# A kernel's beginning rearranged: queries, low-rank products and the query store

**Profiler page.** How to read it: one execution, slowest core, us unless ns; L and a number is a source line. 1 busy time by engine, 2 the same in 40 slices (tenths; PEclk the granted TensorE clock), 3 DMA queues, 4 the chain that set the end, 5 groups by cost and what they waited for, 6 DMA issues and landing times.

```text
span 921.1 us, 18147 instructions
## 1 busy us (share of the span) xinstructions
PE 845.7 (92%) x6736; PEld 721.1 (78%) x6736; DVE 647.1 (70%) x1272; ACT 532.1 (58%) x889; POOL 473.5 (51%) x544
## 2 busy tenths in 40 slices
PE   5893899999999999989999999999986699779997
PEld 4782888888898888869888988888865587657786
DVE  5773468767877777667677778677798726976555
ACT  2464666666666666566666666666776255742222
POOL 5452339576765753567496667424233432347225
PEclk9996899999999999989999999999999899979999
DMA  9839886877788495558777776862661125004301
GB/s 303 188 122 313 251 226 186 229 204 234 216 230 239 145 233 146 172 164 226 227 204 219 217 213 185 243 169 47 155 203 47 47 92 183 2 1 153 122 1 47
DMA packets 81996, 156.71 MB, mean 170 GB/s; under 512 B 13042, under 2 KB 21234, under 8 KB 81778
## 3 DMA queue, kind: packets, MB, share of 16 engines
q1 hardware_dynamic: 78452, 149.25, 56.8%
q10 hardware_dynamic: 3456, 6.29, 1.9%
HBM read 83.15 MB, written 22.02 MB: 114 GB/s over the span
## 4 chain that ended last, share of the span: by engine, by line
PE 71%; DVE 12%; POOL 5%; DMA 4%; issue 4%; ACT 2%; SPq 2%; ACTq 0%; POOLq 0%; DVEq 0%
PE ps L733 10%; PE ps L721 6%; PE ps L702 6%; PE ps L703 6%; PE ps L704 6%; PE ps L692 6%; PE ps L694 5%; PE ps L693 5%; PE ps L751 4%; PE ps L752 3%; DMA craw<-in_ctxT 2%; DVE sm L1206 2%; DVE ptlo L1217 2%; PE ps L797 2%; PE ps L798 2%
## 5 line engine op out<-in xcount | busy, mean ns | idle before, releaser
L954 ACT CAST pthi<-ps 128x512 f16<-128x512 f32 x256 | 150.2, 587 | 184.6 <-PE ps L733 184.0
L515 POOL TENSOR_TENSOR clo<-craw,chi 128x512 fp32r<-128x512 f32 x124 | 162.4, 1332 | 127.4 <-DVE chi L1104 124.2
L1217 DVE TENSOR_TENSOR ptlo<-ps,pthi 128x512 f16<-128x512 f32 x256 | 173.7, 683 | 5.6 <-ACT pthi L954 5.4
L733 PE MATMUL ps<-ident,sm 128*128 128x128 f32 x1024 | 159.3, 278 | 15.7 <-DVE ptlo L1217 12.7
L702 PE MATMUL ps<-whi,chi 128*128 128x256 f32 x512 | 155.8, 304 | 6.5 <-DVE rest L1192 3.9
L948 ACT ACTIVATE sm<-sm,nb 128x1024 f32<-128x1024 f32 x128 | 147.8, 1155 | 0.2
L733 PEld LDWEIGHTS ps<-ident,sm 128*128 128x128 f32 x1024 | 117.4, 141 | 37.1 <-DVE ptlo L1217 7.5
L703 PE MATMUL ps<-whi,clo 128*128 128x256 f32 x512 | 146.4, 286 | 0.0
L704 PE MATMUL ps<-wlo,chi 128*128 128x256 f32 x512 | 146.2, 286 | 0.0
L692 PE MATMUL ps<-chi,whi 128*128 128x512 f32 x256 | 112.7, 440 | 8.8 <-DVE clo L1140 8.6
L1186 DVE SCALAR_TENSOR_TENSOR kparts<-ps,b_k,kparts 128x512 fp32r<-128x512 f32 x64 | 48.0, 750 | 87.4 <-ACT kparts L910 87.3
(11 more groups left out here) (172 smaller groups left out, 1857.0 us busy)
## 6 DMA issues: line engine op xcount, KB each, us to landing
kst<-kparts SPq DMA_DIRECT2D x384, 128.0 KB, 3.4
craw<-in_ctxT SPq DMA_DIRECT2D x128, 256.0 KB, 4.3
lora_scratch<-x_sb ACTq DMA_DIRECT2D x24, 256.0 KB, 4.7
x_sb<-in_fqT SPq DMA_DIRECT2D x24, 256.0 KB, 2.9
x_sb<-in_fsT SPq DMA_DIRECT2D x24, 256.0 KB, 3.5
x_sb<-lora_scratch SPq DMA_DIRECT2D x24, 256.0 KB, 4.6
w_scratch<-f_hi SPq DMA_DIRECT2D x24, 256.0 KB, 2.2
w_scratch<-x_sb SPq DMA_DIRECT2D x24, 256.0 KB, 2.7
```

What stands on the lines that cost most here:

```text
L515: nc.gpsimd.tensor_tensor(clo[:, g % 2, k], craw[:, g % 2, k], chi[:, g % 2, k].bitcast(F32), ALU.subtract).then_inc(s_c_lo, 1)
L733: mm = nc.tensor.transpose(ps[:, 4 + n % TB, ksl(y)], sm[:, h % 2, ksl(4 * t + y)], ident[:])
L954: nc.scalar.copy(pthi[:, n % PTR], ps[:, 4 + n % TB].rearrange("p (y q) -> p y q", y=4)).then_inc(pt_hi, 1)
L1217: nc.vector.tensor_tensor(ptlo[:, n % PTR], ps[:, 4 + n % TB].rearrange("p (y q) -> p y q", y=4), pthi[:, n % PTR], ALU.subtract).then_inc ...
```

**Timings so far.**

- time, median of 3 runs: 927.14 us (927.0 to 928.62)
- the profiled execution: 922.82 us, span 921.1 us, mean granted TensorE clock 0.972
- busy, share of the span: TensorE 92%, VectorE 70%, ScalarE 58%, GpSimd 51%
- chain that ended last: TensorE 71%, VectorE 12%, GpSimd 5%, DMA 4%, issue 4%
- first ten slices of 40 (23 us each), TensorE busy in tenths: 5 8 9 3 8 9 9 9 9 9
- low-rank store, 24 issues of 256 KB: 4.7 us from issue to landing, median

**Reference program.**

```python
# x: (4, 128, 512); ctx: (4, 2048, 512); mask: (1, 1, 128, 2048)
x = x + cross_attention(layernorm(x), ctx, ctx, mask)   # 16 heads of 32, weights Wq, Wk, Wv, Wo with biases
x = x + self_attention(layernorm(x))                    # causal, 16 heads, then a layernorm and Wo
h = layernorm(x)
for blk in range(3):                                    # weights: 4-bit levels, a scale for each group of 16
    y = gelu(layernorm(qlora(h, 2 * blk)))
    h = qlora(y, 2 * blk + 1) + h
x = x + h
# qlora(x, i) = x @ W_i.T + bias_i + (x @ la_i.T) @ lb_i.T
```

**Modification.**

- The four query products come one a step from step -17 on (before: one every second step from -20 on). The layernorm of the tokens is cut into parts at steps -27 to -20: VectorE's moments in two halves, the reciprocal root on GpSimd in 14 chained operations on all four batches at once, the normed tokens in two halves.
- The low-rank products come two a step from step -13 on (before: three in two steps from -17 on); ScalarE copies and stores the even ones, VectorE copies the odd ones and SyncE stores them.
- The queries of the first batch are stored ahead of the others, under a semaphore of their own, and the first query stack waits for that store alone. It is issued at step -10 (before -7). VectorE's first masking, which writes over the stored queries, waits for the rest.
- The loads of the mask and of the low-rank factors come later (step -22), the mask's bias too (step -11). The high part of the first value weights is made by ScalarE.

```diff
-LSTEP = [2 * j // 3 - 17 for j in range(NW)]
-QSTEP = -20
+LSTEP = [j // 2 - 13 for j in range(NW)]
+QSTEP = -17
...
-                for part in range(2):
-                    sp.dma_start(q_store[:, part], qparts[:, part].bitcast(F32)).then_inc(q_out, 16)
+                for signal, tokens in ((q_out0, slice(0, P)), (q_out, slice(P, B * P))):
+                    for part in range(2):
+                        sp.dma_start(q_store[:, part, :, tokens], qparts[:, part, :, tokens].bitcast(F32)).then_inc(signal, 16)
...
+            def lora_store(j):
+                sp.wait_ge(l_ev[1], j // 2 + 1)
+                sp.dma_start(l_dram[j], x_sb[:, j % 4]).then_inc(l_out[j % 4], 16)
...
-                if n == -NG + 3:
+                if n == chunk_step(2) + 1:
                     load_lora()
-                if n == QSTEP + 9:
+                    sp.dma_start(mraw[:], mask).then_inc(s_m, 16)
+                if n == QSTEP + 5:
                     store_queries()
-                if n == QSTEP + 13:
-                    sp.wait_ge(q_out, 32)
+                if n == QSTEP + 7:
+                    sp.wait_ge(q_out0, 32)
                     stack_queries(0)
...
-                                made = max(made, QSTEP + 9 + 2 * h + half)
+                                made = max(made, QSTEP + 6 + 3 * min(h, KSLOTS - 1) + half)
...
-                    if n == max(QSTEP + 14, 16 * (q - 1) - 7):
+                    if n == max(QSTEP + 8, 16 * (q - 1) - 7):
+                        if q == 2:
+                            sp.wait_ge(q_out, 32)
                         stack_queries(q)
                 for j in range(NW):
+                    if j % 2 == 1 and n == LSTEP[j] + 2:
+                        lora_store(j)
...
+            def tokens_rstd():                      # GpSimd
+                ...
+                pool.wait_ge(s_mv, B)
+                chained(nc.gpsimd.tensor_scalar(nh[:], mv[:, :, 1], LN_EPS, -0.5, ALU.add, ALU.mult))
+                chained(nc.gpsimd.tensor_scalar(rs[:].bitcast(I32), nh[:].bitcast(I32), -0.5, RGUESS, ALU.mult, ALU.add))
+                for _ in range(3):
+                    chained(nc.gpsimd.tensor_tensor(rt[:], rs[:], rs[:], ALU.mult))
+                    chained(nc.gpsimd.tensor_tensor(rt[:], rt[:], nh[:], ALU.mult))
+                    chained(nc.gpsimd.tensor_scalar(rt[:], rt[:], 1.5, None, ALU.add))
+                    chained(nc.gpsimd.tensor_tensor(rs[:], rs[:], rt[:], ALU.mult))
...
-                wait(pe, l_ev, j - 3)
+                wait(pe, l_ev[j % 2], j // 2 - 1)
...
-                    if n == QSTEP + 2 * m:
+                    if n == QSTEP + m:
                         queries(m)
...
+            act.wait_ge(s_w[1], 16)
+            nc.scalar.copy(whi[:, 1], wraw[:, 1]).then_inc(s_w_hi1, 1)
...
-                for j in range(NW):
+                for j in range(0, NW, 2):           # ScalarE
                     if n - 1 == LSTEP[j]:
                         lora_copy(j)
...
+                if p == 0:                          # VectorE, mask_half
+                    dve.wait_ge(q_out, 32)
...
+            def lora_copy(j):                       # VectorE
+                dve.wait_ge(l_mm, j + 1)
+                wait(dve, l_out[j % 4], 16 * (j // 4))
+                nc.vector.tensor_copy(x_sb[:, j % 4], ps[:, 4 + j % 4]).then_inc(l_ev[1], 1)
...
-                if n == QSTEP - 7:
-                    token_statistics()
-                if n == QSTEP - 6:
-                    rstd(mark, lambda value: dve.wait_ge(s_vec, value), range(B))
-                    tokens_normed()
+                if n in (QSTEP - 10, QSTEP - 9):
+                    token_statistics([2 * (n - QSTEP + 10), 2 * (n - QSTEP + 10) + 1])
+                if n in (QSTEP - 4, QSTEP - 3):
+                    tokens_normed([2 * (n - QSTEP + 4), 2 * (n - QSTEP + 4) + 1])
                 if n == QSTEP - 1:
                     tokens_low()
-                if n == QSTEP:
+                if n == QSTEP + 6:
                     mask_bias()
...
+                for j in range(1, NW, 2):
+                    if n - 1 == LSTEP[j]:
+                        lora_copy(j)
```

More of the change, by code:

```diff
@@ L260, in build @@
         s_x2, s_bo = sem("x_loaded_again"), sem("out_bias_loaded")
-        q_out = sem("q_stored")
+        q_out0, q_out = sem("first_batch_q_stored"), sem("q_stored")
+        s_w_hi1, s_mv, r_step = sem("first_v_weights_hi"), sem("token_moments"), sem("token_rstd_steps")
         s_w_hi, s_w_lo = sem("kv_weights_hi"), sem("kv_weights_lo")
@@ L304, in build @@
         w_lora, w_lh, w_ls = sem("lora_loaded"), sem("lora_hi"), sem("lora_stacked")
-        l_mm, l_ev = sem("lora_product"), sem("lora_product_copied")
+        l_mm, l_ev = sem("lora_product"), [sem("lora_product_copied_even"), sem("lora_product_copied_odd")]
         l_out = [sem("lora_product_stored%d" % n) for n in range(4)]
@@ L352, in _ @@
             sp.dma_start(be_f[:], f_beta).then_inc(s_cst, 16)
-            sp.dma_start(mraw[:], mask).then_inc(s_m, 16)
             def load_lora():
@@ L506, in kv_weights_lo @@
             def kv_weights_lo(a):
-                pool.wait_ge(s_w_hi, 2 + a + 1)
+                pool.wait_ge(s_w_hi, 1 + a + 1)
                 nc.gpsimd.tensor_tensor(wlo[:, a], wraw1[:, a], whi[:, a].bitcast(F32), ALU.subtract).then_inc(s_w_lo, 1)
@@ L547, in _, with chained @@
             ctx_lo(1)
+            def tokens_rstd():
+                count = [0]
+                def chained(ins):
+                    count[0] += 1
+                    ins.then_inc(r_step, 1)
+                    pool.wait_ge(r_step, count[0])
+                pool.wait_ge(s_mv, B)
[6 more added lines that the diff above has]
+                    chained(nc.gpsimd.tensor_tensor(rs[:], rs[:], rt[:], ALU.mult))
             for n in range(-NG - AHEAD, NG * (NI - 1)):
@@ L555, in _ @@
                     kv_weights_lo(1)
-                if n == QSTEP - 6:
+                if n == QSTEP - 8:
+                    tokens_rstd()
+                if n == QSTEP - 7:
                     pool.wait_ge(s_wq_hi, 1)
@@ L660, in tokens_transposed @@
                 pe.wait_ge(s_id, 5)
-                pe.wait_ge(s_xn, 1)
+                pe.wait_ge(s_xn, B)
                 for k in range(KD):
@@ L765, in _ @@
                 if n == 0:
-                    pe.wait_ge(l_ev, NW)
+                    pe.wait_ge(l_ev[0], NW // 2)
+                    pe.wait_ge(l_ev[1], NW // 2)
                 if 0 <= n < NT:
@@ L964, in lora_copy @@
                 if j == 0:
-                    act.wait_ge(s_xn, 1)
+                    act.wait_ge(s_xn, B)
                 wait(act, l_out[j % 4], 16 * (j // 4))
-                nc.scalar.copy(x_sb[:, j % 4], ps[:, 4 + j % 4]).then_inc(l_ev, 1)
-                act.wait_ge(l_ev, j + 1)
+                nc.scalar.copy(x_sb[:, j % 4], ps[:, 4 + j % 4]).then_inc(l_ev[0], 1)
+                act.wait_ge(l_ev[0], j // 2 + 1)
                 act.dma_start(l_dram[j], x_sb[:, j % 4]).then_inc(l_out[j % 4], 16)
@@ L1001, in _ @@
                             ctx_hi(g, k)
-                if n == QSTEP - 7:
+                if n == QSTEP - 9:
                     query_weights_high()
@@ L1006, in _ @@
                 for m in range(KD):
-                    if n == QSTEP + 2 * m + 1:
+                    if n == QSTEP + m + 1:
                         queries_high(m)
@@ L1140, in _, with token_statistics, tokens_normed @@
                 nc.vector.tensor_tensor(clo[:, 0, k], craw[:, 0, k], chi[:, 0, k].bitcast(F32), ALU.subtract).then_inc(s_c_lo0, 1)
-            kv_weights_hi(0, 1, wraw)
-            dve.wait_ge(s_w_hi, 2)
+            dve.wait_ge(s_w_hi1, 1)
             nc.vector.tensor_tensor(wlo[:, 1], wraw[:, 1], whi[:, 1].bitcast(F32), ALU.subtract).then_inc(s_w_lo1, 1)
-            def token_statistics():
+            def token_statistics(tiles):
                 dve.wait_ge(s_x, 16)
-                for b in range(B):
+                for b in tiles:
                     seen = mark(nc.vector.bn_stats(stats[:, b], x_sb[:, b]))
[L1149 to L1158, removed]
+                for b in tiles:
+                    dve.wait_ge(s_vec, seen - (len(tiles) - 1) + tiles.index(b))
+                    nc.vector.bn_aggr(mv[:, b], stats[:, b]).then_inc(s_mv, 1)
+            def tokens_normed(tiles):
+                dve.wait_ge(r_step, 14)
+                for b in tiles:
+                    nc.vector.tensor_scalar(xn0[:, b], x_sb[:, b], mv[:, b, 0:1], rs[:, b:b + 1],
+                                            ALU.subtract, ALU.mult).then_inc(s_xn, 1)
             def tokens_low():
```

**After the run.** Run time stayed within half a per cent, up by 0.46%.

The changed kernel takes 930.54 us (median; 926.46 to 941.41), the kernel before 926.47 us in the same series. The ratio is 1.0046, 95% interval 1.0026 to 1.0067: slower by 0.46%, about 4 us, where 10 us less had been forecast. (One of the 17 executions, the one of 941.41 us, is left out of the ratio as disturbed.) The profiled execution took 931.0 us with a span of 929.3 us, against 921.1 before.

A forecast was written before the change was run, and what follows sets the result against it. The prediction took TensorE as the bound, with idle waits in the first 110 us worth at most 15.5 us. It expected 10 us off the beginning, kept to the end: 927.1 - 10 = 917 us, range 908 to 928.

The forecast's parts named there:

- The 11.6 us are a queue in the wrong order: Before the first score: TensorE waits 11.6 us for stacked queries because SyncE issues key stacks before the query stack.
- The low-rank sum: Before step 0: products start at about 58 us, six buffer rounds take 33 to 46 us, end 91 to 104, middle 98.
- the crowded end of the range: Low-rank rounds before step 0: with a store landing in the crowded 6.92 us, a round takes about 7.7 us.
- the 4.5 us that the sum takes off: Start of the low-rank products: 51.6 us less 4.5, plus two queries and four steps, gives about 58 us.
- Most of the 3.9 us should go: Run-up: TensorE's 3.9 us behind VectorE's token statistics and root mostly go, with the root on GpSimd and statistics split.
- The strongest way to the other side: Odd stores wait in SyncE's line: rounds of 10 us, step 0 at 118 us, about 935 us; chance of slower 0.13.
- TensorE stays the bound behind it, so the gain stays: After the beginning: all steps are shifted and TensorE stays the bound, so the 10 us gained are kept.

**Why the prediction was wrong.**

**The main cause.** All 24 low-rank products must be copied before the first softmax tile (step 0). The change gives them a later start and a faster pace, and the pace does not make up for the start. The first copy came about 13.7 us later (at 67.1 us in place of 53.4), from the first to the last copy it took 46.5 us in place of 55.5, and so the last copy ended 4.6 us later (113.6 in place of 108.9); the first softmax weights were read out of PSUM 5.1 us later. The new low-rank part alone, put into the kernel before, made it slower by 0.39% (interval 0.17 to 0.60), and the whole change by 0.46% (0.26 to 0.67). By 66 us the kernel before had six of the 24 stores issued, the changed kernel none; from there until the first softmax tile the DMA engines are 92 to 93% busy at 284 to 285 GB/s in both kernels. In that stretch each round through the four buffers waits for a store: an odd product's store stands 3.5 us, in the mean, in SyncE's line before it is issued, and lands 3.5 us later. VectorE stood 13.4 us for stores to land, with the stacks of the next factors behind its copies, and TensorE waited 8.3 us for stacks, 3.5 for a copy and 5.4 at step 0, 17.2 us in all, where the query wait had been 11.6.

**A second wall.** The change also spreads the key stacks, so that the fourth head's is issued at step -2 and not -5. ScalarE waits 6.0 us for it just ahead of the last low-rank copy. With the low-rank part and the early loads that it needs put back in the changed kernel the ratio to the kernel before was 1.0043; 23 of the 24 copies had ended at 100.1 us, but ScalarE waited 10.5 us for that key stack ahead of the last one and of step 0. With the key stacks' steps alone put back the ratio was 1.0093; with both put back 1.0015 (0.9986 to 1.0043), no slowdown that can be measured. So neither alone brought the time back; the key stack's own share of the loss was not measured.

**"The 11.6 us are a queue in the wrong order", TensorE's wait for the query stack before the first score, with an upper bound of 15.5 us to gain: half right.** The wait did vanish, but it was not time that a better order gives back. With 32 KB stored in place of 256 for each low-rank product, and no order changed, the same wait in the kernel before fell to 6.2 us and the first softmax weights came 7.5 us earlier. So about half of the wait hung on the bytes of these stores; the rest may be order, but with the queries early and the low-rank part, its loads and the key stacks as before, the time was no better than before (ratio 1.0015): step 0 then waited for a load of a part of ctx behind the key stacks in the same queue. And with the new low-rank part alone in the kernel before, the query stack landed as late as ever (92.0 us, 91.3 before), yet TensorE waited only 3.7 us for it: what it had lost ahead of that point came off the wait.

**The low-rank sum, "about 58 us" for the start, 33 to 46 us for six rounds of store, copy and product, "middle 98" for the end: the step that failed.** Measured: the first product at 65.1 us, its copy at 67.1, the last copies end at 113.6. From the first copy these are 46.5 us, 7.7 us a round, the crowded end of the range and not its middle. Even that end had given 104 us, ahead of the 108.9 of the kernel before; of the 9.6 us more the start makes 7.1, and the way from the first product to the first copy, which the sum puts at nothing, 2.0.

The start: the 4.5 us that the sum takes off as gained ahead of it, for which it names no row, did not come. TensorE's waits ahead of the first product, without the start of the kernel, were 5.8 us where they had been 5.2, and its work there grew by 13.1 us where the sum has 11.2. Part of that work ran at a lower granted clock: 0.79 in 40 to 50 us, between its two levels of 1.2 and 2.4 GHz, where it had been 1.00.

The round: it was not long because stores landed late, as with the 6.92 us of the forecast's crowded case. They landed in 3.8 us (ScalarE's) and 3.3 us (SyncE's) at the median, sooner than the 4.7 us before. What the sum puts at nothing is the time for which a copied odd product waits for SyncE to issue its store, 3.5 us in the mean and up to 8.1, with VectorE's next copies and stacks in line behind it.

**"Most of the 3.9 us should go", TensorE's wait behind the token statistics and their root: right for that wait, wrong for the sum.** The root on GpSimd ended as late as VectorE's had (29.7 and 29.6 us), and VectorE was free meanwhile. But then GpSimd went on to the low part of the query weights, while VectorE normed the tokens. VectorE's timeline of the changed kernel:

```profile
29.75 6.10 DVE L1187 TENSOR_SCALAR sm<-x_sb,mv,rs 128x512 f32<-128x512 f32 x2
...
36.71 1.94 DVE L1187 TENSOR_SCALAR sm<-x_sb,mv,rs 128x512 f32<-128x512 f32 x2
```

And GpSimd's:

```profile
29.73 1.14 POOL L532 TENSOR_TENSOR vh_even<-rest,vh_even 128x512 bf16<-128x512 f32 x1
30.82 4.75 POOL L587 TENSOR_TENSOR wq_lo<-wq_raw,wq_hi 128x2048 fp32r<-128x2048 f32 x1
```

Two batches took 6.10 us, about the time of GpSimd's two instructions beside them (1.14 + 4.75), where all four had taken 2.61 us before. TensorE waited 4.9 us for the tokens. The Trainium skill, "SBUF — State Buffer", section "SBUF: two separate sides", says that VectorE in some modes and GpSimd lock a pair of ports against each other for a whole instruction; the two timelines agree with it, and no run here tried the order the other way.

**"The strongest way to the other side", odd stores in SyncE's line behind key and query stacks, a round of 10 us, step 0 at 118 us and 935 us: the line was there, but it was not the cause by itself.** An odd buffer's round took 8.1 us in the mean, and step 0 came at 113.7 us. With the odd stores issued by ScalarE the wait before the issue fell from 3.5 to 1.2 us, but the stores took 5.1 us to land in place of 3.5, the late key stack still held step 0, and the kernel took 931.73 us (ratio 1.0058), no better.

**"TensorE stays the bound behind it, so the gain stays": right, for a loss.** ScalarE reads the softmax weights of the cross-attention 5.1 us late at the first and 6.0 us at the last. The fifth came 7.2 us late: TensorE was busy for 0.58 us from 108 to 114 us, and in the next 6 us the granted clock was 0.56, nearly the lower of its two levels, where it had been 1.00 in the kernel before.

**What stays open.** Six stores of 256 KB at 284 GB/s are 5.5 us, just the delay at the first eviction, but that is not proof that bytes alone made the loss: with 32 KB stored in place of 256 in both, the changed kernel's first eviction (108.3 us) was still 6.2 us behind that of the kernel before (102.2). How much of the loss is bytes, how much the round trips and SyncE's line, and how much the key stack can't be told from these runs. The times inside the kernels come from one execution each, and kernels that are the same up to the first low-rank product differ by up to 4.1 us in when it begins; the slowdown itself rests on the medians.

**What to carry to other kernels.**

A wait at the head of a list names what came last, not what is scarce: before pricing it as a gain, look at the transfer rate of that stretch, and if the DMA engines are busy nearly throughout, as here (92 to 93%), ask which bytes would go, and not only which order would change. A round through buffers is to be priced with the line in which its store stands before it is issued, and not with the landing alone. Work that uses transfers is best started while the transfers are idle: the old start at 51.6 us used such a gap, the new one left it empty. And a change of many parts is to be taken apart from both ends, since two walls of equal height hide each other when only one is taken away.

**What had not been expected of the hardware.**

The time that SyncE needs to issue a transfer is not fixed. One part of a key stack (128 KB) took it 1.23 to 1.71 us at 71 to 76 us in the changed kernel, where the DMA share was 1.02, and 0.51 to 0.66 us at 96 to 99 us in the kernel before, where it was 0.72. So the length of SyncE's line can't be priced from one stretch for another. With the odd stores moved to ScalarE three such parts still took 4.72 us.
